# A clamp as a tensor-tensor operation, weight preparation spread over other steps, and a feed-forward layer's first products in three passes of rounded parts

### What does this kernel compute?

```python
def attn_layer(x, Wqkv, qs, ksc, Wo):          # 16 heads of 64, window 32
    q, k, v = split(x @ Wqkv)
    q = q / max(norm(q), 1e-12) * qs           # and k in the same way
    q, k = rotary(q), rotary(k)
    return local_attention(q, k, v) @ Wo
def ffn_layer(x, g, bln, W1, b1, W2, b2):
    xn = (x - mu) / sqrt(var + 1e-05) * g + bln
    hg = xn @ W1 + b1                          # 128 -> 2 * 341
    a, gate = split(hg)
    return a * gelu(gate) @ W2 + b2
for i in range(6):
    x = attn_layer(shift_tokens(x), Wqkv[i], q_scale[i], k_scale[i], Wo[i]) + x
    x = ffn_layer(shift_tokens(x), ln_g[i], ln_b[i], W1[i], b1[i], W2[i], b2[i]) + x
```

### Which lines change?

Five things change. The clamp of the sum of squares, a tensor-scalar operation with a constant, becomes a tensor-tensor operation with a tile `least` that holds the constant. The preparation of the next layer's weights moves from steps 0 and 6 to steps 4 (high part), 5 (rotary table) and 10 (low part). `xnT` is split into a rounded high part (a copy on ScalarE at step 5) and a low part (a subtraction on VectorE at step 6). The first feed-forward weights, 682 columns of `fw`, are split in the same way on GpSimd, at steps 5 and 6 of every iteration. Each of the six first products becomes three matmuls of these parts (high by high, high by low, low by high) in place of one fp32 matmul. The semaphore `ones` counts one more.

```diff
--- before.py
+++ after.py
@@ -585,7 +585,7 @@
             "av oev wo xr "
-            "xf sh xsd xc xn xnt xnT "
+            "xf sh xsd xc xn xnt xnT xnh xnl w1h w1l "
             "gate ge act aa u w2 xw "
@@ -608,6 +608,7 @@
             sq = sb("sq", [P, 512], bctx)
             ss = sb("ss", [P, 4, 8], bctx)
             ssc = sb("ssc", [P, 4, 8], bctx)
+            least = sb("least", [P, 8], bctx)
             lg = sb("lg", [P, 4, 8], bctx)
             inv = sb("inv", [P, 2, 4, 8], bctx)
             t2 = sb("t2", [P, 2, 512], bctx)
@@ -631,6 +632,8 @@
             yo = sb("yo", [P, TILES, DIM], bctx)
             xs = sb("xs", [P, TILES, DIM], bctx)
             xnT = sb("xnT", [P, SEQ], bctx)
+            xn_p = [sb(f"xn_{n}", [P, SEQ], bctx, F32R) for n in ("hi", "lo")]
+            w1_p = [sb(f"w1_{n}", [P, 2 * HID], bctx, F32R) for n in ("hi", "lo")]
             gel = sb("gel", [P, 3, SEQ], bctx)
             def ints(base):
@@ -681,7 +684,7 @@
                         for half in range(2):
                             move_values(it + 1, 0, half)
-                sp.wait_ge(S["ones"], 5)
+                sp.wait_ge(S["ones"], 6)
                 load_chunk(0)
                 for half in range(2):
                     move_values(0, 0, half)
@@ -744,13 +747,22 @@
                             pool.tensor_tensor(xs[:, :, :], xs[:, :, :],
                                                rstd[:, :].unsqueeze(2).to_broadcast([P, TILES, DIM]),
                                                ALU.mult).then_inc(S["xn"], 16)
+                        elif k == 5 and not first:
+                            pool.wait_ge(S["fw"], 16 * (layer_of(it - 1) + 1))
+                            at_least(pool, S["aa"], base - 16)
+                            pool.tensor_copy(w1_p[0][:, :], fw[:, 0:2 * HID]).then_inc(S["w1h"], 16)
+                        elif k == 6 and not first:
+                            pool.wait_ge(S["w1h"], base)
+                            pool.tensor_tensor(w1_p[1][:, :], fw[:, 0:2 * HID], w1_p[0][:, :],
+                                               ALU.subtract).then_inc(S["w1l"], 16)
                 pool.memset(kT[:, :, 0:WINDOW], 0.0).then_inc(S["ones"], 1)
                 pool.memset(vz[:, :], 0.0).then_inc(S["ones"], 1)
+                pool.memset(least[:, :], 1.0e-24).then_inc(S["ones"], 1)
                 pool.memset(gel[:, 2, :], 0.0).then_inc(S["u0"], 1)
                 pool.wait_ge(S["u0"], 1)
                 pool.memset(gel[BIAS_ROW:BIAS_ROW + 1, 2, :], 1.0).then_inc(S["ones"], 1)
-                pool.wait_ge(S["ones"], 5)
+                pool.wait_ge(S["ones"], 6)
                 copy_in(0, -32)
                 copy_in(1, -16)
                 for c in range(3):
@@ -828,7 +840,10 @@
                 def hidden(i, first_col, done):
                     lo, m = HCH[i]
-                    pe.matmul(YB[0:m, :], fw[:, first_col + lo:first_col + lo + m], xnT[:, :], start=True,
+                    cols = slice(first_col + lo, first_col + lo + m)
+                    pe.matmul(YB[0:m, :], w1_p[0][:, cols], xn_p[0][:, :], start=True, stop=False)
+                    pe.matmul(YB[0:m, :], w1_p[0][:, cols], xn_p[1][:, :], start=False, stop=False)
+                    pe.matmul(YB[0:m, :], w1_p[1][:, cols], xn_p[0][:, :], start=False,
                               stop=True).then_inc(done, (4, 4, 8)[i])
                 def body(it, first=False, last=False, tail=False):
@@ -923,8 +938,8 @@
                             else:
                                 pe.wait_ge(S["xr"], base + 4)
                             if i == 0:
-                                pe.wait_ge(S["fw"], 16 * (layer_of(it - 1) + 1))
-                                pe.wait_ge(S["xnT"], base)
+                                pe.wait_ge(S["w1l"], base)
+                                pe.wait_ge(S["xnl"], base)
                             hidden(i, HID, S["gate"])
                         elif k in (11, 12, 13):
                             i = k - 11
@@ -947,7 +962,7 @@
                                                         start=(i == 0), stop=(i == 2))
                             last_mm.then_inc(S["w2"], 16)
-                pe.wait_ge(S["ones"], 5)
+                pe.wait_ge(S["ones"], 6)
                 transpose_x(-16)
                 pe.wait_ge(S["xlo"], 16)
                 for c in range(4):
@@ -1053,6 +1068,8 @@
                             act.wait_ge(S["fw"], 16 * (layer_of(it - 1) + 1))
                             nc.scalar.activation(xnT[:, :], YB[:, :], ACT.Identity, bias=fw[:, FW_G + 1:FW_G + 2],
                                                  scale=fw[:, FW_G:FW_G + 1]).then_inc(S["xnT"], 16)
+                            act.wait_ge(S["xnT"], base)
+                            nc.scalar.copy(xn_p[0][:, :], xnT[:, :]).then_inc(S["xnh"], 16)
                         elif k == 9:
                             act.wait_ge(S["ge"], base)
                             m = HCH[2][1]
@@ -1067,7 +1084,7 @@
                     layernorm_rstd(nc, mv_o[:, r], eps, log_var_o[:, r], rstd_o[:, r], ln_o[1], ln_o[2], ln_o[3], 4 * b, 4)
                 nc.scalar.preload_act_table_set(EXP_LN)
-                act.wait_ge(S["ones"], 5)
+                act.wait_ge(S["ones"], 6)
                 shifted_high(-16)
                 copy_xs(-16)
                 for c in range(4):
@@ -1100,6 +1117,9 @@
                     dve.wait_ge(S["st"], 16 * it + 16)
                     at = 3 * INNER * ((it // BATCH + 1) % 2) + CHUNK * (it % BATCH)
                     dve.tensor_copy(whi[:, bass.ds(at, CHUNK)], stage[:, 0:CHUNK]).then_inc(S["hi"], 16)
+
+                def split_table(it):
+
                     piece = 2 * (it % BATCH)
                     dve.tensor_tensor(tab[:, bass.ds(4 * TILES * ((it // BATCH + 1) % 2) + piece, 2), :],
                                       ctab[:, bass.ds(piece, 2), :],
@@ -1135,7 +1155,7 @@
                     dve.tensor_reduce(ss[:, c, :], sq[:, :].rearrange("p (h e) -> p h e", e=HD), AX_X,
                                       ALU.add).then_inc(S["ss0"], 1)
                     dve.wait_ge(S["ss0"], n + 1)
-                    dve.tensor_scalar(ssc[:, c, :], ss[:, c, :], 1.0e-24, None, ALU.max).then_inc(S["ss"], 1)
+                    dve.tensor_tensor(ssc[:, c, :], ss[:, c, :], least[:, :], ALU.max).then_inc(S["ss"], 1)
                 def unit_copy(n, t, c):
                     half, isk = divmod(c, 2)
@@ -1187,9 +1207,11 @@
                                             OB[:, 0:256].rearrange("p (j q) -> p j q", j=2)).then_inc(S["oev"], 1)
                         if k == 1 and not tail and not last:
                             shifted_low(base)
-                        elif k == 0 and not tail and not last:
+                        elif k == 4 and not tail and not last:
                             split_high(it)
-                        elif k == 6 and not tail and not last:
+                        elif k == 5 and not tail and not last:
+                            split_table(it)
+                        elif k == 10 and not tail and not last:
                             split_low(it)
                         if first:
                             continue
@@ -1200,6 +1222,10 @@
                             dve.wait_ge(S["xsd"], base)
                             dve.wait_ge(S["xf"], base)
                             layernorm_stats(dve, lambda j: xs[:, j, :], stats, mv, ln_f[0], ln_f[1], base - 16, 16)
+                        elif k == 6:
+                            dve.wait_ge(S["xnh"], base)
+                            dve.tensor_tensor(xn_p[1][:, :], xnT[:, :], xn_p[0][:, :],
+                                              ALU.subtract).then_inc(S["xnl"], 16)
                         elif k in (7, 8, 9):
                             i = k - 7
                             m = HCH[i][1]
@@ -1245,7 +1271,7 @@
                 for part in range(2):
                     dve.memset(xs0[part][:, :].bitcast(F32), 0.0).then_inc(S["ones"], 1)
-                dve.wait_ge(S["ones"], 5)
+                dve.wait_ge(S["ones"], 6)
                 shifted_low(-16)
                 for c in range(4):
                     rope(c, 0, c, 0)
```

### Where does the old version spend its time?

How to read it: one execution, slowest core, us unless ns; L and a number is a source line. 1 busy time by engine, 2 the same in 40 slices (tenths; PEclk the granted TensorE clock), 3 DMA queues, 4 the chain that set the end, 5 groups by cost and what they waited for, 6 DMA issues and landing times. The chain is left out here.

```text
span 5632.8 us, 143091 instructions
## 1 busy us (share of the span) xinstructions
PE 5006.4 (89%) x45920; PEld 3522.6 (63%) x45920; DVE 4883.9 (87%) x10385; ACT 3974.4 (71%) x12306; POOL 2747.3 (49%) x2604
## 2 busy tenths in 40 slices
PE   8999999978888888888888888888888888888887
PEld 5666666656666666666666666666666666666665
DVE  7888888878889888898888888988888888888897
ACT  3444444557778777777777787877777777777785
POOL 5555555544444444454444454444444444444443
PEclk9999999989999999999999999999999999999998
DMA  1000000011111111111111111111111111111111
GB/s 43 3 3 3 3 3 3 3 40 37 41 37 40 39 47 39 37 42 37 46 38 40 37 40 47 39 40 39 39 45 41 37 39 37 39 44 39 37 40 51
DMA packets 106210, 190.43 MB, mean 34 GB/s; under 512 B 20064, under 2 KB 26976, under 8 KB 105056
## 3 DMA queue, kind: packets, MB, share of 16 engines
q1 hardware_dynamic: 105440, 180.50, 11.9%
HBM read 25.23 MB, written 4.19 MB: 5 GB/s over the span
## 5 line engine op out<-in xcount | busy, mean ns | idle before, releaser
L733 POOL TENSOR_TENSOR pr<-pr,rs 128x384 f32<-128x384 f32 x768 | 635.9, 828 | 1612.5 <-DVE rs L1177 1612.5
L1024 ACT ACTIVATE pr<-SB,nms,inv 128x96 f32<-128x96 f32 x3072 | 1283.4, 427 | 178.9 <-DVE nms L1168 80.6
L717 POOL TENSOR_TENSOR rot<-rot,t 128x512 f32<-128x512 f32 x768 | 995.9, 1297 | 7.7 <-DVE t L1129 7.7
L778 PE MATMUL Q<-whi,xs_hi 128*128 (+1 forms) x1152 | 637.2, 553 | 295.1 <-DVE kT L1148 139.3
L1127 DVE TENSOR_TENSOR rot<-raw,tab 128x512 f32<-128x512 f32 x768 | 677.5, 882 | 118.8 <-ACT raw L988 118.8
L722 POOL TENSOR_TENSOR rot<-rot,inv 128x512 f32<-128x512 f32 x384 | 401.2, 1045 | 648.1 <-ACT inv L1000 648.1
L1024 ACT ACTIVATION_READ_ACCUMULATOR pr<-SB,nms,inv 128x1 f32 x3072 | 610.0, 199 | 0.0
L988 ACT COPY raw<-Q 128x512 f32<-128x512 f32 x768 | 453.6, 591 | 197.1 <-PE Q L780 196.6
L1129 DVE TENSOR_TENSOR t<-raw,tab 128x512 f32<-128x512 f32 x768 | 563.7, 734 | 0.0
L1135 DVE TENSOR_REDUCE ss<-sq 128x8 f32<-128x512 f32 x768 | 517.9, 674 | 49.0 <-ACT sq L1006 48.3
L822 PE MATMUL OB<-prT,v 96*64 96x64 f32 x12288 | 551.8, 235 | 0.6 <-ACT prT L1040 0.6
(11 more groups left out here) (138 smaller groups left out, 11360.7 us busy)
## 6 DMA issues: line engine op xcount, KB each, us to landing
v<-vt SPq DMA_DIRECT2D x384, 192.0 KB, 2.5
v<-vt SPq DMA_DIRECT2D x384, 128.0 KB, 2.4
v<-vt SPq DMA_DIRECT2D x288, 64.0 KB, 1.9
stage<-in_next SPq DMA_DIRECT2D x47, 224.0 KB, 2.7
v<-vz SPq DMA_DIRECT2D x96, 64.0 KB, 1.9
fw<-in_fw SPq DMA_DIRECT2D x6, 537.0 KB, 3.6
wo<-in_wo SPq DMA_DIRECT2D x6, 512.0 KB, 4.5
x_scratch<-x1s SPq DMA_DIRECT2D x8, 256.0 KB, 2.0
```

Of the source, the lines that this page charges most:

```text
L717: pool.tensor_tensor(rot[:, c, :], rot[:, c, :], t2[:, c % 2, :], ALU.add).then_inc(S["rot0"], 1)
L733: pool.tensor_tensor(pr[:, k % 2, :, :], pr[:, k % 2, :, :], rs[:, k % 2, :].unsqueeze(2).to_broadcast([P, 4, KEYS]), ALU.mult).then_inc(S ...
L778: pe.matmul(dst, hi, whi[:, cols], start=True, stop=False)
L1024: nc.scalar.activation(pr[:, k % 2, unit, :], SH[:, h, j * KEYS:(j + 1) * KEYS], ACT.Exp, bias=nms[:, k % 2, unit:unit + 1], scale=inv[:, ...
```

### What were the times without the change?

| what | value |
|---|---|
| median of three runs | 5632.62 us (5627.69 to 5635.53) |
| the profiled execution: its own time, its span | 5634.6 us, 5632.8 us |
| TensorE, matmuls | 5006.4 us busy, 89% |
| TensorE, weight loads (beside the matmuls) | 3522.6 us, 63% |
| VectorE | 4883.9 us, 87% |
| ScalarE | 3974.4 us, 71% |
| GpSimd | 2747.3 us, 49% |
| granted TensorE clock, mean | 0.949 of full speed |

### What happened to the run time?

The kernel now needs 0.6% more time.

| | before | after |
|---|---|---|
| median | 5633.22 us (4 runs) | 5666.22 us (4 runs, 5661.6 to 5671.58) |
| ratio | | 1.006, 95% interval 1.0044 to 1.0076 |
| profiled span | 5632.8 us | 5659.8 us |
| VectorE busy | 4883.9 us | 4987.0 us |
| GpSimd busy | 2747.3 us | 2886.2 us |

What follows compares the result with a forecast made beforehand. The prediction took a ring from exponentials through VectorE's sum, clamp and scaled maximum to bound the kernel, not TensorE or its clock. Its terms summed to +1.4 us in each of 47 iterations, some 65 us: 5695 us, range 5630 to 5760.

Steps and rivals of the forecast that it cites:

- the ring of exponentials, square, sum, clamp, maximum and scaled maximum: In each of 768 steps: this chain sets the pace, so three-pass products on TensorE shorten almost nothing.
- The clamp as a tensor-tensor operation: Clamp on VectorE: the new form still waits for GpSimd, as the scaled maximum does; 0 us.
- The moved weight preparation: Steps 0, 5 and 10: -0.3 us from casts leaving the first step, about +0.5 us from the new places.
- a relief of 0.3 us: First step: moving the casts out gives -0.3 us an iteration, since ScalarE was ready only 0.29 us before the clamp.
- charged 0.5 us for steps 5 and 10: Table product and low part now before the sum: about +0.5 us together, partly hidden under the wait for GpSimd.
- the bound by ScalarE: First step: ScalarE, busy with its own copies, was ready only 0.29 us before the clamp, limiting the gain.
- TensorE's clock: In the steps that change: neither TensorE nor its clock sets the pace.
- The W1 parts on GpSimd: Copy and subtraction of 682 columns ahead of the rotation; clamp and scaled maximum wait behind both: about +1.2 us.
- The low part of `xnT`: On VectorE: about as long as the low part that leaves step 6, so it comes out even.
- The strongest way to the other side: Tensor-tensor clamp doesn't wait for GpSimd: 0.4 us less in most of 768 steps, about 5400 us; chance of faster 0.2.

### Why was the prediction right in its direction, and where two of its steps missed?

The kernel took 5666.22 us where 5695 was forecast, in the range of 5630 to 5760, and slower as forecast. The main cause of the slowdown is the making of the parts for the three-pass products, on VectorE and GpSimd, inside the ring of each step (a ring is the chain of operations that each step must go through before the next can start). Alone, with the clamp and the places of the weight preparation as before, it makes the kernel 87 us slower (5727.09 us, ratio 1.0155). The moved weight preparation gives most of that back: alone it makes the kernel 63 us faster (5577.2 us, ratio 0.989). The new form of the clamp gives nothing (alone: ratio 0.9998, interval 0.9988 to 1.0009).

**What paces a step.** The prediction took it for the ring of exponentials, square, sum, clamp, maximum and scaled maximum, and neither TensorE nor its clock. For the steps of the products this held. With all parts made but the products left as fp32, which gives up what the three passes save (0.96 us in place of 1.13 us each), the kernel kept its time: 5671.7 us and the ratio 1.006 of the full change. With the clamp freed of its wait the kernel fell to 5487.19 us, 2.7%. For step 2 it did not hold: there the kernel before waited for TensorE at the lower level of its clock in 18 of 44 iterations, and that was one result of the work in step 0 that the change moves.

**The clamp as a tensor-tensor operation: 0 us.** Right. The trace of before already held the test: the scaled maximum, a tensor-tensor operation on four columns, took 0.65 us and ended with GpSimd's operation, 3062.77 against 3062.75. After the change the clamp's minimum, median and maximum were 166, 578 and 1245 ns, against 170, 580 and 1247. The Trainium skill says so too, on the page "SBUF — State Buffer", section "Who interferes with whom": a VectorE instruction with two SBUF inputs contends with a GpSimd instruction that reads SBUF, and the port pair that they share is an exclusive lock. The traces agree: the clamp's 0.17 us became 1.23 us beside a rotation of 1.27 us, and both ended together.

**The moved weight preparation: +0.2 us an iteration.** Wrong, and in the sign. The prediction gave step 0 a relief of 0.3 us, and charged 0.5 us for steps 5 and 10. Moving it alone shortened the iteration by 1.36 us; without the 0.53 us of step 6, which the prediction had booked against the new low part of `xnT`, that is -0.83 us where +0.2 was forecast. The charge was about right: steps 4, 5 and 10 grew by 0.48 us together. The relief was mis-sized: 1.31 us in place of 0.3 (steps 0 and 1 together 0.80 us, step 2 0.62 us, less 0.11 us given back in step 15). Two readings made it so.

The first is the bound by ScalarE. The prediction took it from one row, the logarithm with 0.29 us of idle time before it. But the ring goes through the exponentials, which come behind the logarithm on ScalarE, and in the same step they waited another 0.24 us for VectorE's scaled maximum. With VectorE earlier both waits fall away and ScalarE's own work runs closer together. From the exponentials of step 0 to those of step 1 it took 6.02 us in the mean before and 5.28 us with the preparation moved, 0.74 us less. ScalarE does bound the step then: the exponentials start 0.38 us after the scaled maximum has ended, right behind the inverse norm. So the bound was rightly named and put 0.4 us too near.

The second is TensorE's clock, which the prediction put at nothing. In the kernel before, the late scaled maximum of step 0 held back the copy for which TensorE stood 2.19 us. Behind that the granted clock fell from the upper level (1.00) to the lower (0.50), a product of 0.39 us took 0.63 us, and in step 2 VectorE waited 1.21, 0.51 and 0.37 us for TensorE. Step 2 took 6.62 us in the 18 iterations of low clock and 5.16 us in the other 26. With the preparation moved the clock was low there in none and the step took 5.14 us.

**The W1 parts on GpSimd: +1.2 us.** The number was met, in part by luck. With them made once and not in every iteration the iteration was 1.21 us shorter (5607.71 us, ratio 0.9946, against 1.006). But without step 15 it was 1.63 us shorter, and step 15 was 0.42 us longer, and by the lengths at high and low clock some 0.3 us of that go with TensorE's clock: low there in 16 of 44 iterations, against 1 in the changed kernel. The prices of the operations were 0.82 and 2.08 us where 1 and 1.4 were estimated. The way was the forecast one: clamp and scaled maximum, 12 columns between them, end with GpSimd's operations of 1.27 to 2.09 us.

**The low part of `xnT`: even with the low part that leaves step 6.** Right as far as the runs tell: the parts of `xnT`, with their copy on ScalarE and the products, cost 0.62 us an iteration, and the work that left step 6 had cost 0.53 us.

So the sum was 1.4 us an iteration as forecast and 0.47 us as measured, and the difference is nearly all one term: 1.03 us too little relief from the moved preparation. (1.4 us in each of 47 iterations is 66 us and gives 5698 us, not 5695.) The strongest way to the other side, a clamp that doesn't wait, had its condition wrong: the tensor-tensor form waits. With the clamp written as a reduction it came about in part: 5487.19 us, where 5400 was named.

What stays open: how much of the 0.62 us is the ScalarE copy and how much VectorE's subtraction wasn't separated. Nor is it shown why the clock fell so seldom in step 15 of the changed kernel, nor why step 15 takes 8.42 us even at a high clock with the clamp as a reduction, where it takes 7.70 to 7.85 us in the others.

### What carries over to other kernels?

A very small operation that takes long is a wait: lay its end beside the ends of GpSimd's operations, and look for another operation in the same trace that already has the form that the change would give it. It shows for nothing whether the new form waits too.

An idle time before one instruction is not all the slack of its engine. Follow the engine on to the instruction through which the next link of the ring goes, and add what it waits there: here 0.24 us more before the exponentials, and 0.74 us of gain in the step where 0.3 was expected.

Look at the granted clock step by step and iteration by iteration. Its mean of 0.949 looked harmless, and hid 18 iterations of 44 in which one step was 1.4 us longer.

And when work is moved to an engine with time to spare, count what waits for that engine's operations, not only how busy it is: GpSimd was at 49%, and 2.9 us of new work an iteration cost 1.21 us of it.

### What did the runs show of the hardware?

- A VectorE reduction with one input in SBUF never waited for GpSimd: 169 to 174 ns in all of 768 clamps, where the tensor-scalar form took 170 to 1247 and the tensor-tensor form 166 to 1245. The Trainium skill, "SBUF — State Buffer", section "Who interferes with whom", states that a tensor_reduce doesn't contend on this chip; the trace agrees, also for the sums, 0.67 us beside running rotations.
- The wait goes both ways. The rotation on GpSimd, 1.27 us, took 1.73 us when a tensor-tensor operation of VectorE was in front of it.
- TensorE's granted clock went down behind a stand: in the kernel before it fell to 0.50 of full speed in step 1 behind 2.18 to 2.20 us of standing (18 iterations of 44, and step 2 was 1.4 us longer each time), and never where TensorE had stood 0.5 to 1.6 us at that place.
- Freeing the clamp gave 152 us of some 278 us of clamp time (5.9 us in each of 47 iterations), and some 0.6 of the 3.1 us an iteration came with the clock of step 2. The rest came back as other waits: in step 6 a scaled maximum took 0.97 us and a subtraction of 384 columns 1.30 us, where they take 0.16 and 0.55 us without a wait.
- GpSimd's subtraction of 682 columns, written as rounded fp32, took 2.08 us, 3.0 ns a column, where its 512-column product with a broadcast input took 1.04 us, 2.0 ns a column, and its rounding copy of 682 columns 0.82 us, 1.2 ns a column.
